# Another order of the same operations in the steady blocks of a fused attention and feed-forward kernel

## The diff under test

ORDER, the table of the steady bodies, is replaced by another order of the same steps on all five engines. The steps of y lose their number, which is not used. The table of the first body stays. A load of an activation table stands wherever ScalarE goes from a function of one table to one of another (Gelu in a2 and a3 against exp and tanh in e and a1); there are six such places in a body before and ten after.

```diff
--- before.py
+++ after.py
@@ -40,16 +40,16 @@
     X2.0 X2.1 v+ m.0+ to.1 i.0+ o.1 x2.0 kr.1+ n2.1 rx+ S.1+ lr+ x2.1 s.1+ e.0+ qr.1+ m.1+
 """)
 ORDER = steps("""
-    L1.0 i.1 S.2 L1.1 L1.2 s.2 Q.0+ g.0 p.0 L1.3 l.0 lt+ L1.4 a1.0 a1.1 lc+ S.3 S.4 f.0 e.1 p.1 a1.2 l.1 L1.5 lx+
-    D.0 h.0 l.2 g.1 L1.6 S.5 l.3 h.1 l.4 D.1 l.5 l.6 l.7 a1.3 f.1 g.2 a1.4 i.2 L1.7 i.3 f.2 h.2 i.4 g.3 f.3 g.4 p.2
-    K+ w2.0 h.3 s.3 PV.0 PV.1 f.4 i.5 g.5 f.5 a1.5 L2.0 kw+ L2.1 g.6 L2.2 f.6 g.7 h.4 L2.3 f.7 L2.4 L2.5 a1.6 q.0+
-    S.6 S.7 m.2 L2.6 L2.7 p.3 Q.1+ m.3 h.5 w2.1 D.2 D.3 a1.7 PV.2 PV.3 s.4 h.6 m.4 L3.0 L3.1 b2.0 k+ h.7 e.2 nh.0
-    s.5 w2.2 e.3 L3.2 e.4 a2.0 To.0 a2.1 a2.2 e.5 b2.1 a2.3 a2.4 p.4 m.5 b2.2 b2.3 L3.3 w2.3 b2.4 s.6 s.7 PV.4 b2.5
-    w2.4 w2.5 b2.6 w2.6 b2.7 w2.7 a2.5 a2.6 PV.5 O.0 m.6 m.7 i.6 L3.4 L3.5 nh.1 p.5 kr.0+ D.4 b3.0 nm.0 nm.1 a2.7
-    q.1+ st+ b3.1 b3.2 e.6 L3.6 nh.2 PV.6 to.0 PV.7 o.0 V+ b3.3 w3.0 i.7 To.1 w3.1 e.7 D.5 mv b3.4 L3.7 a3.0 a3.1
-    b3.5 a3.2 nh.3 qw+ O.1 L4.0 S.0+ D.6 b3.6 L4.1 p.6 a3.3 p.7 S.1+ nm.2 n2.0 nm.3 w3.2 a3.4 a3.5 v+ D.7 b3.7 a3.6
-    kr.1+ X2.0 to.1 sy o.1 s.0+ n2.1 w3.3 a3.7 m.0+ x2.0 qr.0+ qr.1+ i.0+ X2.1 x2.1 rx+ e.0+ L4.2 y.0 z.0 z.1
-    L4.3 s.1+ m.1+ lr+
+    S.2 i.1 L1.0 L1.1 p.0 L1.2 lt+ s.2 S.3 l.0 Q.0+ a1.0 l.1 D.0 a1.1 S.4 p.1 l.2 L1.3 L1.4 g.0 L1.5 e.1 l.3 h.0 l.4
+    lc+ g.1 L1.6 a1.2 l.5 f.0 l.6 l.7 h.1 f.1 a1.3 i.2 D.1 w2.0 g.2 a1.4 h.2 f.2 L1.7 g.3 K+ f.3 g.4 f.4 i.3 a1.5
+    h.3 i.4 S.5 s.3 PV.0 p.2 g.5 kw+ PV.1 L2.0 L2.1 f.5 g.6 h.4 L2.2 L2.3 L2.4 f.6 S.6 a1.6 g.7 L2.5 f.7 i.5 lx+ S.7
+    L2.6 q.0+ a1.7 w2.1 h.5 L2.7 PV.2 m.2 m.3 h.6 PV.3 s.4 p.3 m.4 w2.2 D.2 Q.1+ k+ L3.0 h.7 b2.0 p.4 a2.0 L3.1 w2.3
+    e.2 L3.2 b2.1 e.3 s.5 e.4 w2.4 i.6 a2.1 b2.2 a2.2 m.5 PV.4 To.0 D.3 w2.5 b2.3 s.6 e.5 kr.0+ b2.4 L3.3 b2.5 a2.3
+    nh.0 a2.4 PV.5 s.7 a2.5 m.6 O.0 b2.6 w2.6 w2.7 p.5 b2.7 a2.6 st+ L3.4 a2.7 b3.0 q.1+ nh.1 m.7 b3.1 nm.0 w3.0 mv
+    e.6 D.4 L3.5 b3.2 i.7 nh.2 b3.3 kr.1+ b3.4 L3.6 PV.6 PV.7 a3.0 V+ To.1 qw+ L3.7 e.7 to.0 O.1 nm.1 D.5 w3.1 o.0
+    p.6 p.7 a3.1 b3.5 a3.2 nh.3 nm.2 L4.0 b3.6 a3.3 a3.4 S.0+ S.1+ w3.2 L4.1 a3.5 D.6 n2.0 nm.3 v+ L4.2 D.7 to.1
+    b3.7 X2.0 o.1 s.0+ n2.1 X2.1 a3.6 qr.0+ sy qr.1+ w3.3 L4.3 i.0+ m.0+ a3.7 x2.0 x2.1 rx+ y z.0 z.1 lr+ s.1+ m.1+
+    e.0+
 """)
 MISC_WORK = ("To", "O", "X2", "Q", "K", "V")
 HEAD_WORK = ("Q", "K", "V")
```

## What the kernel has to compute

```python
def xattn(q, k, v, Wq, Wk, Wv, Wo, bo):          # H = 16, d = 16
    qh = einsum('bse,hed->bhsd', q, Wq)          # kh, vh likewise
    scores = where(causal, einsum('bhsd,bhtd->bhst', qh, kh) / sqrt(d), -1e9)
    out = einsum('bhst,bhtd->bhsd', softmax(scores), vh)
    return concat_heads(out) @ Wo.T + bo

def ffn(x, ...):                                 # tlin(x, w, s) = x @ w.T * s
    h = silu(tlin(x, w1_w, w1_s)) * tlin(x, w2_w, w2_s)      # 256 -> 1024
    h = gelu(tlin(h, h1_w, h1_s), approximate=False)         # 1024 -> 1024
    h = gelu(tlin(h, h2_w, h2_s), approximate=False)         # 1024 -> 1024
    return tlin(h, w3_w, w3_s)                               # 1024 -> 256

x = x + tanh(g_xattn) * xattn(layernorm(x), ctx, ctx, ...)
x = x + tanh(g_ffn) * ffn(layernorm(x), ...)
```

## Baseline

| | us |
|---|---|
| median of three runs | 1783.09 (1780.82 to 1783.31) |
| the profiled execution | 1782.42 |
| its span | 1780.2 |
| TensorE matmul busy | 1717.8 (96%) |
| TensorE weight load busy | 1473.0 (83%) |
| VectorE (DVE) busy | 1316.9 (74%) |
| ScalarE (ACT) busy | 1313.5 (74%) |
| GpSimd (POOL) busy | 1093.8 (61%) |

### Profiler output for the unedited kernel

How to read it: one execution, slowest core, us unless ns; L and a number is a source line. 1 busy time by engine, 2 the same in 40 slices (tenths; PEclk the granted TensorE clock), 3 DMA queues, 4 the chain that set the end, 5 groups by cost and what they waited for, 6 DMA issues and landing times.

```text
span 1780.2 us, 39563 instructions
## 1 busy us (share of the span) xinstructions
PE 1717.8 (96%) x11078; PEld 1473.0 (83%) x11078; DVE 1316.9 (74%) x2771; ACT 1313.5 (74%) x3022; POOL 1093.8 (61%) x1647
## 2 busy tenths in 40 slices
PE   4599999999999999999999999999999999999998
PEld 3488888888888888888888888888888888888886
DVE  4877777777777777777777777777777777777764
ACT  3677777777777778777778777777777778777774
POOL 3567556567656567656667656656755656765652
PEclk7699999999999999999999999999999999999999
DMA  8544444544444544444544444554444444444420
GB/s 291 198 115 119 124 136 136 141 120 116 124 130 136 141 129 113 118 133 132 147 132 114 114 133 133 143 142 112 120 125 136 136 141 117 118 121 132 118 60 7
DMA packets 362523, 229.29 MB, mean 129 GB/s; under 512 B 274688, under 2 KB 332288, under 8 KB 360960
## 3 DMA queue, kind: packets, MB, share of 16 engines
q1 hardware_dynamic: 360336, 217.14, 43.9%
q10 hardware_dynamic: 2160, 11.81, 1.7%
HBM read 113.53 MB, written 41.94 MB: 87 GB/s over the span
## 4 chain that ended last, share of the span: by engine, by line
PE 87%; issue 3%; DVE 3%; ACT 1%; POOL 1%; DVEq 0%; POOLq 0%; ACTq 0%
PE ffn L983 68%; PE work L923 12%; PE pv L974 3%; PE s_bank L958 2%; PE work L1063 2%; DVE x L737 1%; DVE x2n L751 1%; DVE stats L740 1%; ACT probs L823 0%; DVE moments L743 0%; POOL hb L515 0%; DVEq L252 0%; DVE full L653 0%; POOL ha L510 0%; ACT L840 0%
## 5 line engine op out<-in xcount | busy, mean ns | idle before, releaser
L983 PE MATMUL ffn<-hb,W 128*128 128x512 f32 x2048 | 504.4, 399 | 1.4 <-POOL hb L515 1.3
L660 DVE TENSOR_REDUCE full<-ffn 128x256 f32<-128x512 f32 x512 | 349.4, 687 | 180.9 <-PE ffn L983 176.5
L983 PE MATMUL ffn<-ha,W 128*128 128x512 f32 x2048 | 479.8, 391 | 1.2 <-POOL ha L510 1.2
L983 PEld LDWEIGHTS ffn<-ha,W 128*128 128x128 f32 x2048 | 378.2, 188 | 80.6 <-POOL ha L510 2.4
L983 PEld LDWEIGHTS ffn<-hb,W 128*128 128x128 f32 x2048 | 375.2, 188 | 82.2 <-POOL hb L515 8.6
L823 ACT ACTIVATE probs<-probs,exp_bias 128x128 f32<-128x128 f32 x1024 | 320.9, 390 | 42.9 <-POOL exp_bias L478 41.8
L470 POOL TENSOR_TENSOR p_parts<-probs,p_parts 128x512 f16<-128x512 f32 x256 | 298.5, 1166 | 20.5
L983 PE MATMUL ffn<-x2T_hi,W 128*128 128x256 f32 x1024 | 257.7, 288 | 1.2 <-DVE full L653 0.6
L515 POOL TENSOR_TENSOR hb<-full,hb 128x256 fp32r<-128x256 f32 x256 | 187.4, 737 | 113.1 <-ACT full L841 105.3
L983 PE MATMUL ffn<-x2T_lo,W 128*128 128x256 f32 x1024 | 254.2, 284 | 0.0
L841 ACT ACTIVATE full<-full,cols 128x256 f32<-128x256 f32 x512 | 253.0, 494 | 0.0
(11 more groups left out here) (86 smaller groups left out, 2438.9 us busy)
## 6 DMA issues: line engine op xcount, KB each, us to landing
k<-k_saved SPq DMA_DIRECT2D x256, 128.0 KB, 2.7
q<-q_saved SPq DMA_DIRECT2D x256, 128.0 KB, 2.7
k_saved<-k_parts SPq DMA_DIRECT2D x32, 512.0 KB, 2.9
q_saved<-q_parts SPq DMA_DIRECT2D x32, 512.0 KB, 2.9
wnat<-in_ffn_w ACTq DMA_DIRECT2D x11, 1024.0 KB, 6.4
xT<-in_x_T SPq DMA_DIRECT2D x32, 256.0 KB, 3.2
cT<-in_ctx_T SPq DMA_DIRECT2D x32, 256.0 KB, 3.3
x_in<-in_x SPq DMA_DIRECT2D x32, 256.0 KB, 3.6
```

The source lines that it names most:

```text
L660: dve.tensor_reduce(full[:, m % 4], src[:].rearrange("p (a t) -> p t a", a=2), AX_X, ALU.add).then_inc(done, 1)
L983: return pe.matmul(dst, w, h, **flags)
```

## Expected

TensorE was taken to set the time, busy 1295.09 of 1300.00 us. ScalarE's chain ending 3.3 us later would stall it in each of 31 blocks, 102 us in all, giving 1879 us, range 1825 to 1915 us.

## Measured

The edit cost 10.5% of the run time.

The changed kernel takes 1968.46 us (1965.95 to 1970.36, four runs), the kernel before 1782.91 us; the ratio is 1.1054 with a 95% interval of 1.1041 to 1.1067. That is 185.6 us more, or 6.0 us for each of the 31 bodies that hold both a feed-forward and an attention part.

The account below looks back on a forecast made before the run.

Parts of the forecast that it names:

- the place and the direction: Second hidden layer: the next layer's first output needs all eight Gelu pairs, so TensorE would stall; slower by over 0.2%: 0.90.
- the chain's delay: ScalarE, second layer's first sum to its last Gelu: ends at 968.3 against 964.98, a TensorE stall of 3.3 us per block.
- the first load can still hide: ScalarE, moved first Gelu of the second hidden layer: its table load was taken to cost the chain nothing.
- The remaining terms: ScalarE's chain from 951.7: eight Gelu pairs 6.5 us, four groups of exponentials 5.0, four table loads 5.1.
- I add nothing: ScalarE, third layer's first Gelus and last exponentials: two further loads meet idle time, so no cost was added.
- the other moves may give back the 0.2 us a block: Rest of the reordering: might recover the 0.2 us a block that TensorE's weight load waits for hb.

## Review

### Why the time rose nearly twice as far as was predicted

**The main cause.** The first pair of Gelus of the second hidden layer was put ahead of three groups of exponentials on ScalarE. With that one step put back (and POOL's subtraction that reads it), the changed kernel took 1815.01 instead of 1968.46 us; with that one step moved in the kernel before, and nothing else, that kernel took 1971.12 instead of 1781.12 us. The Gelu has to wait for the first sum of its layer, and on an engine that runs in order the exponentials, which had been ready, now wait with it and then bring two more table loads. The next layer needs all eight pairs for its first output tile, so TensorE stands.

**Right: the place and the direction.** The prediction named this step, said that the chain on ScalarE, from the first sum of the second hidden layer to its last Gelu, would end too late for the next layer's first output tile, and gave slower a chance of 0.90. In the one body whose rows were read, the stretch from the start of the second layer to the last input tile of the third layer's first output grew from 18.02 to 22.78 us.

**Wrong: the chain's delay was put at 3.3 us a body and measured 4.76.** The step that failed is "the first load can still hide", by which the table load of the moved Gelu was left out of the sum. It did not hide: ScalarE stood idle for 3.30 us and made the 1.28 us load only behind the wait. With a tiny Gelu ahead of that wait, so that the load came early, the kernel took 1932.83 us: 35.6 us or 1.15 us a body came back. The remaining terms (eight pairs of Gelus, four groups of exponentials, four loads) were put at 16.6 us and took 16.88 in the body read, from 991.35 to 1008.23.

**Wrong: "I add nothing" for two further loads, and "the other moves may give back the 0.2 us a block".** The two loads stand around the first Gelus of the third layer (a3.0) and the last exponentials (e.7). With the first step alone put back, 34 us were still missing, 1815.01 against 1781.12 us. When a3.0 and the DMA transpose D.5, which the change had put behind a store, were also put back, the kernel took 1781.48 us. So these two places hold the 34 us between them. Two waits are seen. With the first step alone put back, TensorE stood 0.97 us in each of 26 bodies for the transposed tile. With only the transpose put back in the changed kernel, that wait went, but 2 us returned and not 39, as a wait for a sum of VectorE took its place (0.52 us a body). This sum stands behind VectorE's subtraction, which needs the second pair of Gelus, and the added loads delay that pair: in the body read of the changed kernel VectorE waited 5.81 us for it, and TensorE's weight load then 0.42 us for the sum. How the 34 us divide between the loads and the transpose stays open.

**Not in the sum: the clock.** In the changed kernel TensorE was busy for 0.47 of the 3.50 us from 1001.50, and its granted clock (1.00 is the higher of its two levels, 2.4 GHz) then stood at 0.50, that is 1.2 GHz, from 1006.50 to 1009.00. Windows of these stretches and of the one behind them (start and end, length, busy us and instructions of TensorE's matmuls, its weight loads, VectorE, ScalarE and POOL, then the granted clock):

```profile
1001.50:1005.00 3.50, 0.47 (x10) 0.29 (x9) 1.95 (x4) 3.46 (x9) 2.94 (x4) 1.00 0.33 75
1006.50:1009.00 2.50, 2.50 (x8) 1.84 (x6) 1.69 (x7) 2.48 (x7) 2.41 (x6) 0.50 0.80 229
1009.50:1015.50 6.00, 6.00 (x36) 4.68 (x34) 2.75 (x6) 5.93 (x12) 4.57 (x8) 1.00 0.78 210
```

Here the slow matmuls mostly fall in time in which the layer waits for Gelus anyway: in the rest of this body the clock was 1.00. Where the Gelu step was moved alone in the kernel before, the slow clock came later. The stretch up to the third layer's last input tile grew by 4.24 us there, and the stretch behind it by 2.65 us more in the body read and by about 1.9 us on average (an estimate: 190.0 us over 31 bodies, less 4.24 us each), though TensorE was idle for 0.21 us of it in both kernels. A stall of an engine that is busy for 1295.09 of 1300.00 us can thus cost more than its length.

**The rivals.** That the kernel lost time to late transposes was the reading that the wait table suggests, with 100.7 us. With POOL's split of the probabilities moved earlier, so that the transpose came in time, that wait vanished and the kernel took 1976.99 us: the layer's last input tile came as late as before (22.81 us after the start of the second layer, and 22.78 in the changed kernel), and the later stretch ran at a granted clock of 0.95. That each load costs 1.28 us wherever it stands, 159 us in all, is refuted by two kernels with eight loads each: they took 1815.01 and 1971.12 us.

### What to carry to other kernels

On an in-order engine, ask of every step what it waits for before asking how long it takes: a short step that waits for a late sum delays all that stands behind it, and a table load stands behind the wait of the operation that needs it unless an earlier operation asks for the same table. The advice of the Trainium skill, in "ScalarE: Activation LUTs", section "Table sets: the hidden batching unit", to batch activations by table set agrees with these runs as far as loads stand on the chain that sets the end: there the first load alone was worth 35.6 us. Put a suspected place back alone, and move it alone in the old kernel; a wait that ends last in the table may only be the first of two that end together.

### What the runs showed of the hardware that was not expected

A table load took 1.28 us and nothing beside it: in the body after, a Gelu, the load and the exponentials stand at these times, without a gap to speak of.

```profile
940.29 0.49 ACT L841 ACTIVATE full<-full,cols 128x256 f32<-128x256 f32 x1
940.80 1.28 ACT L823 ACT_TABLE_LOAD   x1
942.09 1.28 ACT L823 ACTIVATE probs<-probs,exp_bias 128x128 f32<-128x128 f32 x4
```

The Trainium skill, in "ScalarE: Activation LUTs", section "What ACT_TABLE_LOAD costs", gives about 1283 ns for the load, with which the trace agrees, and about 1380 ns of draining besides, which this trace does not show: from the end of the Gelu at 940.78 to the start of the exponential at 942.09 only 1.31 us pass. The measurement decides here.

The granted clock of TensorE fell to its lower level not while the engine idled but after it had taken up work again: it was 1.00 in the idle stretch from 1001.50 and 0.50 from 1006.50, and in the kernel before with the one step moved it was 0.53 for 7 us in which TensorE was busy throughout.
